# Four passes of a graph network: the 16 comparisons that build a selection matrix become one broadcast comparison, and 16 attention products become one call

## The chip, the cores and the metric

The kernel runs on one core of a Trainium2 chip. The metric is the device time of one execution in microseconds (us). The engines are named as the profile names them: PE is TensorE (matmuls; PEld its weight loads), DVE is VectorE, ACT is ScalarE, POOL is GpSimd, SP is SyncE. POOL does almost no arithmetic here: it issues the indirect DMAs (gathers and scatters of rows by an index in SBUF), and the profile counts the issuing of each as a busy POOL instruction, `DMA_INDIRECT`.

## What is computed

Four layers on a graph of 12,500 nodes with 128 features and 200,000 edges sorted by target; after each, `x = layernorm(x + layer(x))`. Cut to what matters here:

```
L0: msg = gelu(bn(x[src]) @ W1 + b1); mean of msg per target   -> dense layer
L1: msg = relu(concat(x[src], ef) @ Wn1 + bn1) @ Wn2 + bn2     -> sum per target
    with ef = (relu(edge_attr @ We1 + be1) @ We2 + be2) * sigmoid(edge_weight @ Wt + bt)
L2: two graph convolutions, each a sum over edges of dinv-scaled rows of h[src]
L3: attention: alpha = softmax of a score per target and head;
    out = sum over edges of alpha[:, head] * v[src]            -> dense layer
```

## The kernel before

Edges are cut into tiles of 128 (one edge per partition), 1,568 tiles, which are worked on in halves of 16 tiles (`HB = 16`): a pass has `NPASS = 49` turns of a loop with two halves each (`s` = 0 or 1, two sets of buffers), 98 halves. The passes that the change touches, in the order of time:

- `scatter_pass` (L0): edges sorted by target are added up by source, so POOL issues a scatter with add for each tile (L1507, `acc<-to_add,idx_buf`).
- `message_pass` (L1): works in groups of 4 tiles (`GT = 4`, 392 groups); POOL gathers 8 tiles at a time (L1699, `m_got`).
- `edge_pass`, twice, as E2 and E3 (L2): POOL gathers the 16 tiles of a half (L1263, `E_got`).
- `attention_pass` (L3): POOL gathers the 16 tiles of a half (L2024, `a_got`).

In all of them PE adds up the edges of a tile that have the same target by a matmul with a selection matrix: `onehot[e, r] = (rank[e] == r)`, 128 x 128, where `rank` is the number of the edge's target within its tile. DVE builds it from `iota_run` (0 to 127 in every partition, float32) and the tile's ranks (one number per partition), with one `tensor_scalar` comparison for each tile (L1277, L1388, L1820, L2041). In the scatter pass a second matrix, `same` (L1396), says which edges of a tile have the same source; its input is a transposed row of sources in PSUM. `earlier` (L1400) is `same` times a triangle, 16 tiles in one call. In the attention pass DVE multiplies the gathered values by the weight of their head, one call for each tile (L2074, `a_msg`).

Each engine runs its own program, ordered by hand; they meet at semaphores. In an edge pass, for a half: POOL waits until DVE has copied the indices (L1273) and then issues 16 gathers; PE waits for all 16 and for `onehot`, and does 16 matmuls; ACT copies them out of PSUM; SP stores them. DVE starts a half of the next turn when PE has finished the same half of this one:

```
dve.wait_ge(sums_ready[s].sem, sums_ready[s].at(4 * i))
nc.vector.tensor_copy(idx_buf[:, s, :], src_T[:, halves(i, s)]).then_inc(idx_ready[s].sem, 1)
```

so that it builds the matrices of a half while POOL gathers the other half. In the attention pass DVE waits for the gathers of a half, works out the scores, makes `a_msg` once ACT has brought the weights, copies the next indices (L2081), and goes on at once to the next half's ranks and `onehot` (L2039, L2041). In the message pass a step of DVE is: add the gathered rows to a product in PSUM (L1810), make `ef` (L1816), the four comparisons (L1820), a copy out of PSUM (L1827).

Of the kernel before, what the change touches and what calls it, by code (L numbers as in the profile page):

```python
# [5 lines left out]
ALU = mybir.AluOpType  # L6
# [4 lines left out]
N, F, E = 12500, 128, 200000  # L11
H, HD, KINDS, EC = 4, 32, 3, 64
# [6 lines left out]
TE = 128  # L19
FULL, REM = E // TE, E % TE  # L20
HB = 16
# [54 lines left out]
def build(nc, a, out, ctx):  # L76
# [38 lines left out]
    iota_run = sb("iota_run", [128, 128])  # L115
# [17 lines left out]
    rank_buf = sb("rank_buf", [128, 2, HB])  # L133
# [4 lines left out]
    def bank(n, k=1):  # L138
        return ps[:, n * 512:(n + k) * 512]
# [1109 lines left out]
    def edge_pass(name, tab_in):  # L1249
        buf = ExitStack()  # L1250
        got = sb(name + "_got", [TE, 2, HB, F], at=buf)
        onehot = sb(name + "_onehot", [TE, 2, HB, TE], at=buf)
        sums = sb(name + "_sums", [TE, 2, HB, F], at=buf)
        with nc.Block() as block:
            @block.gpsimd
            def _(pool):
                with pool.Fori(0, NPASS) as i:
                    for s in range(2):

                        pool.wait_ge(idx_ready[s].sem, idx_ready[s].at(i + 1))  # L1260
                        pool.sem_inc(pause.sem, 1)
                        for t in range(HB):
                            nc.gpsimd.indirect_dma_start(got[:, s, t, :], None, tab_in, bass.IndirectOffsetOnAxis(  # L1263
                                ap=idx_buf[:, s, t:t + 1], axis=0)).then_inc(gathered[s].sem, 16)

            @block.vector
            def _(dve):
                with dve.Fori(0, NPASS) as i:
                    for s in range(2):

                        dve.wait_ge(sums_ready[s].sem, sums_ready[s].at(4 * i))
                        dve.sem_inc(pause.sem, 1)
                        nc.vector.tensor_copy(idx_buf[:, s, :], src_T[:, halves(i, s)]).then_inc(idx_ready[s].sem, 1)  # L1273
                        nc.vector.tensor_copy(rank_buf[:, s, :], rank_T[:, halves(i, s)]).then_inc(dve_chain.sem, 1)
                        dve.wait_ge(dve_chain.sem, dve_chain.at(2 * i + s + 1))
                        for t in range(HB):
                            ins = nc.vector.tensor_scalar(onehot[:, s, t, :], iota_run[:, :], rank_buf[:, s, t:t + 1],  # L1277
                                                          None, ALU.is_equal)
                        ins.then_inc(onehot_ready[s].sem, 1)

            @block.tensor
            def _(pe):
                with pe.Fori(0, NPASS) as i:
                    for s in range(2):
                        pe.wait_ge(onehot_ready[s].sem, onehot_ready[s].at(i + 1))
                        pe.wait_ge(gathered[s].sem, gathered[s].at(16 * HB * (i + 1)))

                        pe.wait_ge(evacuated[s].sem, evacuated[s].at(4 * i))
                        for t in range(HB):
                            b = bank(4 * s + t // 4)  # L1290
                            ins = nc.tensor.matmul(b[:, (t % 4) * F:(t % 4 + 1) * F], onehot[:, s, t, :], got[:, s, t, :],  # L1291
                                                   start=True, stop=True)
                            if t % 4 == 3:
                                ins.then_inc(sums_ready[s].sem, 1)

            @block.scalar
            def _(act):
                with act.Fori(0, NPASS) as i:
                    for s in range(2):

                        act.wait_ge(stored[s].sem, stored[s].at(16 * i))
                        for q in range(4):
                            act.wait_ge(sums_ready[s].sem, sums_ready[s].at(4 * i + q + 1))
                            nc.scalar.activation(sums[:, s, 4 * q:4 * q + 4, :].rearrange("p t f -> p (t f)"),  # L1304
                                                 bank(4 * s + q), ACT.Copy).then_inc(evacuated[s].sem, 1)

            @block.sync
            def _(sp):
                with sp.Fori(0, NPASS) as i:
                    for s in range(2):  # L1310
                        sp.wait_ge(evacuated[s].sem, evacuated[s].at(4 * (i + 1)))
                        sp.dma_start(run_view[:, halves(i, s), :], sums[:, s, :, :]).then_inc(stored[s].sem, 16)
                for s in range(2):
                    sp.wait_ge(stored[s].sem, stored[s].at(16 * NPASS))
        for s in range(2):
            idx_ready[s].close(NPASS)
            onehot_ready[s].close(NPASS)
            gathered[s].close(16 * HB * NPASS)
            sums_ready[s].close(4 * NPASS)
            evacuated[s].close(4 * NPASS)  # L1320
            stored[s].close(16 * NPASS)
        dve_chain.close(2 * NPASS)
        buf.close()
# [6 lines left out]
    def scatter_pass():  # L1330
# [32 lines left out]
        with nc.Block() as block:  # L1363
# [10 lines left out]
            def _(dve):  # L1374
                PER = 4
                with dve.Fori(0, NPASS) as i:
                    for s in range(2):
# [6 lines left out]
                        nc.vector.tensor_copy(rank_buf[:, s, :], rank_T[:, halves(i, s)]).then_inc(dve_chain.sem, 1)  # L1384
                        ch.n += 1
                        dve.wait_ge(dve_chain.sem, dve_chain.at(PER * n + 1))
                        for t in range(HB):
                            nc.vector.tensor_scalar(onehot[:, s, t, :], iota_run[:, :], rank_buf[:, s, t:t + 1], None,  # L1388
                                                    ALU.is_equal)
                        dve.wait_ge(src_ready.sem, src_ready.at(n + 1))  # L1390
                        for q in range(4):

                            dve.wait_ge(spread.sem, spread.at(4 * n + q + 1))
                            dve.sem_inc(pause.sem, 1)
                            for t in range(4 * q, 4 * q + 4):
                                ins = nc.vector.tensor_scalar(same[:, s, t, :], bank(4 + q % 2)[:, (t % 4) * TE:(t % 4 + 1) * TE],  # L1396
                                                              src_f[:, s, t:t + 1], None, ALU.is_equal)
                            ins.then_inc(spread_read.sem, 1)
                        dve.wait_ge(spread_read.sem, spread_read.at(4 * (n + 1)))
                        nc.vector.tensor_tensor(earlier[:, s, :, :], same[:, s, :, :],  # L1400
                                                tri[:, :].unsqueeze(1).to_broadcast([TE, HB, TE]), ALU.mult
# [195 lines left out]
    GT, GROUPS = 4, NT // 4  # L1597
# [7 lines left out]
    def message_pass(tab_in):  # L1605
# [85 lines left out]
        with nc.Block() as block:  # L1691
# [93 lines left out]
            def _(dve):  # L1785
# [6 lines left out]
                def step(i, u):  # L1792
# [18 lines left out]
                    if there(i, u, 2):  # L1811
                        g, r = group(i, u, 2)
                        wait(dve, c["ef_ready"], g + 1)
                        wait(dve, c["gate_out"], g + 1)
                        wait(dve, c["z_ready"], g - 1)
                        nc.vector.scalar_tensor_tensor(ef[:, r % 2, :], bank(3), m["be2"][:, 0:1], gate[:, r % 4, :],  # L1816
                                                       ALU.add, ALU.mult).then_inc(c["ef_out"].sem, 1)
                        wait(dve, sums_ready[0], g - 7)
                        for t in range(GT):
                            ins = nc.vector.tensor_scalar(onehot[:, r, t, :], iota_run[:, :],  # L1820
                                                          rank4[:, r // 2, (r % 2) * GT + t:(r % 2) * GT + t + 1], None, ALU.is_equal)
                        ins.then_inc(onehot_ready[0].sem, 1)
                    if there(i, u, 0):
                        g, r = group(i, u, 0)
                        wait(dve, c["ea_turned"], g + 1)
# [171 lines left out]
    def attention_pass(kd_T, kind_T):  # L1997
# [18 lines left out]
        with nc.Block() as block:  # L2016
# [11 lines left out]
            def _(dve):  # L2028
# [3 lines left out]
                with dve.Fori(0, NPASS) as i:  # L2032
                    for s in range(2):
# [3 lines left out]
                        dve.wait_ge(sums_ready[s].sem, sums_ready[s].at(8 * i))  # L2037
                        dve.sem_inc(pause.sem, 1)
                        ch.link(nc.vector.tensor_copy(rank_buf[:, s, :], rank_T[:, halves(i, s)]))  # L2039
                        for t in range(HB):  # L2040
                            ins = nc.vector.tensor_scalar(onehot[:, s, t, :], iota_run[:, :], rank_buf[:, s, t:t + 1],  # L2041
                                                          None, ALU.is_equal)
                        ins.then_inc(onehot_ready[s].sem, 1)
                        dve.wait_ge(gathered[s].sem, gathered[s].at(16 * HB * (i + 1)))
                        dve.sem_inc(pause.sem, 1)

# [23 lines left out]

                        dve.wait_ge(c["ef_out"].sem, c["ef_out"].at(n + 1))
                        dve.sem_inc(pause.sem, 1)
                        for t in range(HB):
                            ins = nc.vector.tensor_tensor(  # L2074
                                msg[:, s, t, 0:F].rearrange("p (h d) -> p h d", h=H), got[:, s, t, 0:F].rearrange("p (h d) -> p h d", h=H),
                                msg[:, s, t, F:F + H].unsqueeze(2).to_broadcast([TE, H, HD]), ALU.mult)
                        ins.then_inc(c["msg_out"].sem, 1)
                        dve.wait_ge(c["msg_out"].sem, c["msg_out"].at(n + 1))
                        dve.sem_inc(pause.sem, 1)

# [287 lines left out]
```

## Time and profile before

| what | value |
|---|---|
| time, median of 3 runs | 13,387.71 us (13,376.58 to 13,388.66) |
| span of the profiled execution | 13,377.1 us |
| busy in the span: POOL, PE, DVE, ACT | 9,508.1, 5,440.8, 4,749.7, 2,793.9 us |
| scatter pass, first to last scatter issued | 570.3 to 3,567.5 us |
| message pass, first to last gather issued | 3,968.4 to 5,928.4 us |
| both edge passes, first to last gather issued | 6,220.5 to 10,454.1 us (a node stage lies between them) |
| attention pass, first to last gather issued | 10,932.8 to 13,026.8 us |

The span runs from the first to the last instruction of the profiled execution, which has no time beside it; the table's first row is of other executions. The five passes follow one another, and the rest of the time lies in node stages between them, which the change doesn't touch.

### The profile page before, as it was taken

Reading aid. Unit: us, or ns where it says so; the run is one execution under the profiler, and the core shown is the slowest. Engines: PE = TensorE matmul, PEld = TensorE weight load, DVE = VectorE, ACT = ScalarE, POOL = GpSimd, SP = SyncE. Lnnn points to the kernel's source line nnn. Section 1 sums busy time; section 2 is a strip of 40 time slices with the busy share of each in tenths; the row PEclk is TensorE's granted clock in tenths of the full one; section 3 lists DMA queues with packets and bytes.
Section 4 is the critical chain, followed back from the end, with each engine's and each line's share of the span. In section 5 each row is a group of like instructions: output and inputs, shape, how many; then the busy total and the mean of one; then the engine's idle time right before and its main releaser. Section 6 shows DMA issues by size and latency. Waiting matters only on the chain. (4 is left out here: it accounts for less than half of the span.)

```text
span 13377.1 us, 137598 instructions
## 1 busy us (share of the span) xinstructions
PE 5440.8 (41%) x30584; PEld 4351.2 (33%) x30584; DVE 4749.7 (36%) x17649; ACT 2793.9 (21%) x4944; POOL 9508.1 (71%) x8658
## 2 busy tenths in 40 slices
PE   0333333333249999974222322232322223333333
PEld 0223233333235555544222222222222222322222
DVE  5233333333246555544111111211111344444445
ACT  4111111111125444431111110011111002222221
POOL 4688888888517777766777776677777657777774
PEclk6666666666669999986666665666666556666665
DMA  4555555555434444443333333333333323333332
GB/s 130 104 70 70 70 70 70 70 70 69 81 114 139 130 134 134 131 116 107 102 105 102 105 102 96 95 105 102 105 102 105 99 82 109 109 108 111 109 105 70
DMA packets 1084637, 1339.69 MB, mean 100 GB/s; under 512 B 421635, under 2 KB 892898, under 8 KB 1034398
## 3 DMA queue, kind: packets, MB, share of 16 engines
q0 software_dynamic: 485344, 579.87, 23.1%
q1 hardware_dynamic: 451982, 689.85, 14.7%
q10 hardware_dynamic: 147248, 69.27, 2.1%
q8 instruction: 23, 0.38, 0.0%
q14 instruction: 40, 0.33, 0.0%
HBM read 711.48 MB, written 626.02 MB: 100 GB/s over the span
## 5 line engine op out<-in xcount | busy, mean ns | idle before, releaser
L1263 POOL DMA_INDIRECT E_got<-table,idx_buf x3136 | 2966.1, 946 | 1084.0 <-issue 975.0
L1507 POOL DMA_INDIRECT acc<-to_add,idx_buf x1568 | 2521.4, 1608 | 499.0 <-issue 289.0
L1291 PE MATMUL ps<-E_got,E_onehot 128*128 128x128 f32 x6272 | 1172.4, 373 | 2837.4 <-DMA E_got<-table,idx_buf 2837.4
L1699 POOL DMA_INDIRECT m_got<-table,idx x1568 | 1483.6, 946 | 876.7 <-issue 474.2
L1291 PEld LDWEIGHTS ps<-E_got,E_onehot 128*128 128x128 f32 x6272 | 1136.0, 285 | 2873.8 <-issue 2873.8
L2024 POOL DMA_INDIRECT a_got<-table,idx_buf x1568 | 1579.4, 1007 | 571.8 <-issue 512.7
L1304 ACT ACTIVATE E_sums<-ps 128x512 f32<-128x512 f32 x784 | 468.0, 597 | 3552.0 <-PE ps L1291 3552.0
L1273 DVE COPY idx_buf<-src_T 128x16 int32 x196 | 40.7, 208 | 3192.7 <-PE ps L1291 3177.0
L1442 PE MATMUL ps<-same,s_onehot 128*128 128x128 bf16 x1568 | 235.0, 304 | 1534.2 <-ACT counts L1471 1533.3
L2109 PE MATMUL ps<-a_msg,a_onehot 128*128 128x136 f32 x3136 | 610.5, 369 | 456.3 <-DVE a_msg L2074 408.6
L2109 PEld LDWEIGHTS ps<-a_msg,a_onehot 128*128 128x128 f32 x3136 | 563.9, 268 | 500.7 <-issue 426.5
L1471 ACT ACTIVATE counts<-ps 128x512 f32<-128x512 f32 x392 | 234.1, 597 | 2251.5 <-DMA acc<-to_add,idx_buf 2123.1
L1442 PEld LDWEIGHTS ps<-same,s_onehot 128*128 128x128 bf16 x1568 | 166.3, 137 | 1570.4 <-ACT counts L1471 1556.4
L1277 DVE TENSOR_SCALAR E_onehot<-iota_run,rank_buf 128x128 f32<-128x128 f32 x3136 | 667.2, 309 | 7.2
L1456 PE MATMUL ps<-rows_in,counts 128*128 128x132 f32 x3136 | 634.5, 364 | 3.2
L1456 PEld LDWEIGHTS ps<-rows_in,counts 128*128 128x128 f32 x3136 | 566.6, 266 | 22.3 <-ACT to_add L1487 22.3
L1396 DVE TENSOR_SCALAR same<-ps,src_f 128x128 bf16<-128x128 f32 x1568 | 414.2, 342 | 431.1 <-PE ps L1427 431.1
L1810 DVE TENSOR_TENSOR m_got<-m_got,ps 128x512 f32<-128x512 f32 x392 | 269.4, 687 | 756.2 <-DMA m_got<-table,idx 546.3
L1411 DVE CAST idx_buf<-spare 128x16 int32<-128x16 f32 x98 | 17.1, 174 | 1441.4 <-DMA acc<-to_add,idx_buf 1440.8
L1711 PE MATMUL ps<-m_got,m_onehot 128*128 128x128 f32 x3136 | 455.6, 289 | 74.8 <-ACT m_got L1769 64.9
L2128 ACT ACTIVATE a_sums<-ps 128x272 f32<-128x272 f32 x784 | 311.3, 397 | 755.4 <-PE ps L2109 736.5
L1732 PE MATMUL ps<-ea_T,w_We 64*128 64x512 f32 x784 | 442.8, 645 | 0.2 <-DVE ea_T L1827 0.2
(370 smaller groups left out, 10760.1 us busy)
## 6 DMA issues: line engine op xcount, KB each, us to landing
runs<-E_sums SPq DMA_DIRECT2D x196, 1024.0 KB
runs<-a_sums SPq DMA_DIRECT2D x98, 1088.0 KB
runs<-m_sums SPq DMA_DIRECT2D x98, 1024.0 KB
rows_in<-by_run ACTq DMA_DIRECT2D x800, 64.0 KB
rows_in<-by_run SPq DMA_DIRECT2D x784, 64.0 KB
E_got<-table,idx_buf POOLq DMA_INDIRECT x3136
ea<-edge_attr SPq DMA_DIRECT2D x97, 512.0 KB
L_parts<-acc SPq DMA_DIRECT2D x40, 644.5 KB
```

Of the source, the lines that this page charges most:

```text
L1263: nc.gpsimd.indirect_dma_start(got[:, s, t, :], None, tab_in, bass.IndirectOffsetOnAxis(ap=idx_buf[:, s, t:t + 1], axis=0)).then_inc(gathe ...
L1277: ins = nc.vector.tensor_scalar(onehot[:, s, t, :], iota_run[:, :], rank_buf[:, s, t:t + 1], None, ALU.is_equal)
L1291: ins = nc.tensor.matmul(b[:, (t % 4) * F:(t % 4 + 1) * F], onehot[:, s, t, :], got[:, s, t, :], start=True, stop=True)
L1304: nc.scalar.activation(sums[:, s, 4 * q:4 * q + 4, :].rearrange("p t f -> p (t f)"), bank(4 * s + q), ACT.Copy).then_inc(evacuated[s].sem, 1)
L1396: ins = nc.vector.tensor_scalar(same[:, s, t, :], bank(4 + q % 2)[:, (t % 4) * TE:(t % 4 + 1) * TE], src_f[:, s, t:t + 1], None, ALU.is_equal)
L1456: ins = nc.tensor.matmul(b[:, (t % 2) * AW:(t % 2 + 1) * AW], counts[:, q % 2, t % 4, :], rows_in[:, s, t, :], start=True, stop=True)
L1507: nc.gpsimd.indirect_dma_start(acc[k], bass.IndirectOffsetOnAxis(ap=idx_buf[:, s, t:t + 1], axis=0), to_add[:, s, t, :], None, compute_op= ...
L1699: nc.gpsimd.indirect_dma_start(got[:, v, t, :], None, tab_in, bass.IndirectOffsetOnAxis(ap=idx4[:, v, t:t + 1], axis=0)).then_inc(gathered ...
L1711: ins = nc.tensor.matmul(bank(5 + r % 2)[:, t * F:(t + 1) * F], onehot[:, r, t, :], got[:, r // 2, (r % 2) * GT + t, :], start=True, stop= ...
L1732: nc.tensor.matmul(bank(2), m["We1"][:, :], ea_T[:, r % 2, :], start=True, stop=True).then_inc(c["hid_ready"].sem, 1)
L2024: nc.gpsimd.indirect_dma_start(got[:, s, t, :], None, table3, bass.IndirectOffsetOnAxis(ap=idx_buf[:, s, t:t + 1], axis=0)).then_inc(gathe ...
L2109: ins = nc.tensor.matmul(bank(4 + q % 4)[:, (t % 2) * RW:(t % 2 + 1) * RW], onehot[:, s, t, :], msg[:, s, t, :], start=True, stop=True)
```

## The change

The comparisons that build the selection matrices of 16 tiles (of 4 in the message pass) become one `tensor_tensor` comparison, in which `iota_run` is repeated for every tile and each rank is repeated along its row of 128. For `same`, 4 tiles are compared in one call, since a PSUM bank holds 4. The attention products of 16 tiles become one call. Semaphores and the order of everything else stay as they are.

```diff
@@ edge_pass (the same edit in attention_pass, and in scatter_pass with a bf16 result) @@
-for t in range(HB):
-    ins = nc.vector.tensor_scalar(onehot[:, s, t, :], iota_run[:, :], rank_buf[:, s, t:t + 1],
-                                  None, ALU.is_equal)
-ins.then_inc(onehot_ready[s].sem, 1)
+nc.vector.tensor_tensor(onehot[:, s, :, :], iota_run[:, :].unsqueeze(1).to_broadcast([TE, HB, TE]),
+                        rank_buf[:, s, :].unsqueeze(2).to_broadcast([TE, HB, TE]), ALU.is_equal
+                        ).then_inc(onehot_ready[s].sem, 1)
@@ scatter_pass, same: four times, q = 0 to 3 @@
-for t in range(4 * q, 4 * q + 4):
-    ins = nc.vector.tensor_scalar(same[:, s, t, :], bank(4 + q % 2)[:, (t % 4) * TE:(t % 4 + 1) * TE],
-                                  src_f[:, s, t:t + 1], None, ALU.is_equal)
-ins.then_inc(spread_read.sem, 1)
+nc.vector.tensor_tensor(same[:, s, 4 * q:4 * q + 4, :], bank(4 + q % 2).rearrange("p (t e) -> p t e", t=4),
+                        src_f[:, s, 4 * q:4 * q + 4].unsqueeze(2).to_broadcast([TE, 4, TE]), ALU.is_equal
+                        ).then_inc(spread_read.sem, 1)
@@ message_pass @@
-for t in range(GT):
-    ins = nc.vector.tensor_scalar(onehot[:, r, t, :], iota_run[:, :],
-                                  rank4[:, r // 2, (r % 2) * GT + t:(r % 2) * GT + t + 1], None, ALU.is_equal)
-ins.then_inc(onehot_ready[0].sem, 1)
+nc.vector.tensor_tensor(onehot[:, r, :, :], iota_run[:, :].unsqueeze(1).to_broadcast([TE, GT, TE]),
+                        rank4[:, r // 2, (r % 2) * GT:(r % 2 + 1) * GT].unsqueeze(2).to_broadcast([TE, GT, TE]),
+                        ALU.is_equal).then_inc(onehot_ready[0].sem, 1)
@@ attention_pass, products @@
-for t in range(HB):
-    ins = nc.vector.tensor_tensor(
-        msg[:, s, t, 0:F].rearrange("p (h d) -> p h d", h=H), got[:, s, t, 0:F].rearrange("p (h d) -> p h d", h=H),
-        msg[:, s, t, F:F + H].unsqueeze(2).to_broadcast([TE, H, HD]), ALU.mult)
-ins.then_inc(c["msg_out"].sem, 1)
+nc.vector.tensor_tensor(
+    msg[:, s, :, 0:F].rearrange("p t (h d) -> p t h d", h=H), got[:, s, :, 0:F].rearrange("p t (h d) -> p t h d", h=H),
+    msg[:, s, :, F:F + H].unsqueeze(3).to_broadcast([TE, HB, H, HD]), ALU.mult).then_inc(c["msg_out"].sem, 1)
```

## Rows read from the trace of the kernel before

**Rows 1.** The page's head: span, then busy time, share and instructions by engine.

```profile
span 13377.1 us, 137598 instructions
PE 5440.8 (41%) x30584; PEld 4351.2 (33%) x30584; DVE 4749.7 (36%) x17649; ACT 2793.9 (21%) x4944; POOL 9508.1 (71%) x8658
```

**Rows 2.** POOL's groups: count | busy us, mean ns | idle before, by releaser.

```profile
L1263 POOL DMA_INDIRECT E_got<-table,idx_buf x3136 | 2966.1, 946 | 1084.0 <-issue 975.0 <-DVE idx_buf L1273 109.1
L1507 POOL DMA_INDIRECT acc<-to_add,idx_buf x1568 | 2521.4, 1608 | 499.0 <-issue 289.0 <-DMA acc<-to_add,idx_buf 186.7 <-ACT to_add L1487 23.3
L2024 POOL DMA_INDIRECT a_got<-table,idx_buf x1568 | 1579.4, 1007 | 571.8 <-issue 512.7 <-DVE idx_buf L2031 56.3 <-DVE idx_buf L2081 2.7
L1699 POOL DMA_INDIRECT m_got<-table,idx x1568 | 1483.6, 946 | 876.7 <-issue 474.2 <-DVE idx L1790 402.5
```

**Rows 3.** The same four lines by themselves: ns min/median/max, first and last start.

```profile
L1263 POOL DMA_INDIRECT E_got<-table,idx_buf x3136: 942/944/1104, 6220.5 to 10454.1; - x196
L1507 POOL DMA_INDIRECT acc<-to_add,idx_buf x1568: 1552/1561/2613, 570.3 to 3567.5; - x196
L2024 POOL DMA_INDIRECT a_got<-table,idx_buf x1568: 942/945/2743, 10932.8 to 13026.8; - x196
L1699 POOL DMA_INDIRECT m_got<-table,idx x1568: 944/945/1014, 3968.4 to 5928.4; - x196
```

**Rows 4.** Timeline, scatter pass: start us, duration us, engine, line [idle before <-releaser].

```profile
2019.13 1.23 DVE L1400 TENSOR_TENSOR earlier<-same,tri 128x2048 bf16<-128x2048 bf16 x1
2019.53 2.25 POOL L1507 DMA_INDIRECT acc<-to_add,idx_buf  x1 [0.30 <-DMA acc<-to_add,idx_buf]
```

**Rows 5.** Timeline, attention pass: products, then the comparisons of the next half.

```profile
12033.32 3.32 DVE L2074 TENSOR_TENSOR a_msg<-a_got,a_msg 128x128 f32<-128x128 f32 x16 [1.39 <-ACT a_msg L2121]
12033.80 1.04 POOL L2024 DMA_INDIRECT a_got<-table,idx_buf  x1 [0.30 <-issue]
12035.14 2.32 POOL L2024 DMA_INDIRECT a_got<-table,idx_buf  x1 [0.30 <-issue]
...
12037.50 3.41 DVE L2041 TENSOR_SCALAR a_onehot<-iota_run,rank_buf 128x128 f32<-128x128 f32 x16
12037.77 0.94 POOL L2024 DMA_INDIRECT a_got<-table,idx_buf  x1 [0.30 <-issue]
```

**Rows 6.** Timeline, edge pass: the comparisons of one half beside the gathers.

```profile
7018.06 3.48 DVE L1277 TENSOR_SCALAR E_onehot<-iota_run,rank_buf 128x128 f32<-128x128 f32 x16
...
7019.03 0.94 POOL L1263 DMA_INDIRECT E_got<-table,idx_buf  x1 [0.30 <-issue]
7020.28 0.94 POOL L1263 DMA_INDIRECT E_got<-table,idx_buf  x1 [0.30 <-issue]
```

**Rows 7.** DVE's groups by shape: count | busy us, mean ns | idle before.

```profile
L1277 DVE TENSOR_SCALAR E_onehot<-iota_run,rank_buf 128x128 f32<-128x128 f32 x3136 | 667.2, 309 | 7.2
L1396 DVE TENSOR_SCALAR same<-ps,src_f 128x128 bf16<-128x128 f32 x1568 | 414.2, 342 | 431.1 <-PE ps L1427 431.1
L1820 DVE TENSOR_SCALAR m_onehot<-iota_run,rank 128x128 f32<-128x128 f32 x1568 | 358.3, 309 | 0.0
L2074 DVE TENSOR_TENSOR a_msg<-a_got,a_msg 128x128 f32<-128x128 f32 x1568 | 327.1, 283 | 128.8 <-ACT a_msg L2121 128.8
L1810 DVE TENSOR_TENSOR m_got<-m_got,ps 128x512 f32<-128x512 f32 x392 | 269.4, 687 | 756.2 <-DMA m_got<-table,idx 546.3 <-PE ps L1719 209.0 <-DVE rank L1801 0.8
L1400 DVE TENSOR_TENSOR earlier<-same,tri 128x2048 bf16<-128x2048 bf16 x98 | 120.1, 1226 | 3.3
L2048 DVE TENSOR_TENSOR picked<-a_got,kind_T 128x64 f32<-128x64 f32 x294 | 58.0, 252 | 853.3 <-DMA a_got<-table,idx_buf 853.3
L812 DVE TENSOR_TENSOR L2a_agg<-L2a_agg,dinv 125x1280 f32<-125x1280 f32 x10 | 14.9, 1492 | 1.5 <-DVE L2a_agg L811 0.3
```

**Rows 8.** Stretches, message pass and E2: PE, PEld, DVE, ACT, POOL busy; PEclk, DMA, GB/s.

```profile
3968.00:5930.00 1962.00, 1888.44 (x9758) 1110.96 (x9758) 1141.73 (x3124) 978.35 (x1563) 1483.62 (x1568) 0.99 0.45 132
6220.00:8190.00 1970.00, 578.97 (x3088) 561.17 (x3089) 363.14 (x1762) 229.84 (x385) 1472.02 (x1556) 0.62 0.33 103
```

More of the change, by code:

```diff
@@ L1386, in _ @@
                         dve.wait_ge(dve_chain.sem, dve_chain.at(PER * n + 1))
-                        for t in range(HB):
-                            nc.vector.tensor_scalar(onehot[:, s, t, :], iota_run[:, :], rank_buf[:, s, t:t + 1], None,
-                                                    ALU.is_equal)
+                        nc.vector.tensor_tensor(onehot[:, s, :, :], iota_run[:, :].unsqueeze(1).to_broadcast([TE, HB, TE]),
+                                                rank_buf[:, s, :].unsqueeze(2).to_broadcast([TE, HB, TE]), ALU.is_equal)
                         dve.wait_ge(src_ready.sem, src_ready.at(n + 1))
@@ L2039, in _ @@
                         ch.link(nc.vector.tensor_copy(rank_buf[:, s, :], rank_T[:, halves(i, s)]))
[L2040 to L2043, printed above, removed]
+                        nc.vector.tensor_tensor(onehot[:, s, :, :], iota_run[:, :].unsqueeze(1).to_broadcast([TE, HB, TE]),
+                                                rank_buf[:, s, :].unsqueeze(2).to_broadcast([TE, HB, TE]), ALU.is_equal
+                                                ).then_inc(onehot_ready[s].sem, 1)
                         dve.wait_ge(gathered[s].sem, gathered[s].at(16 * HB * (i + 1)))
@@ L2072, in _ @@
                         dve.sem_inc(pause.sem, 1)
-                        for t in range(HB):
-                            ins = nc.vector.tensor_tensor(
-                                msg[:, s, t, 0:F].rearrange("p (h d) -> p h d", h=H), got[:, s, t, 0:F].rearrange("p (h d) -> p h d", h=H),
-                                msg[:, s, t, F:F + H].unsqueeze(2).to_broadcast([TE, H, HD]), ALU.mult)
-                        ins.then_inc(c["msg_out"].sem, 1)
+                        nc.vector.tensor_tensor(
+                            msg[:, s, :, 0:F].rearrange("p t (h d) -> p t h d", h=H), got[:, s, :, 0:F].rearrange("p t (h d) -> p t h d", h=H),
+                            msg[:, s, :, F:F + H].unsqueeze(3).to_broadcast([TE, HB, H, HD]), ALU.mult).then_inc(c["msg_out"].sem, 1)
                         dve.wait_ge(c["msg_out"].sem, c["msg_out"].at(n + 1))
```

## The prediction

> **What bounds the kernel now.** The page's head says that POOL is the busiest engine with 71% of the span, DVE has 36% [rows 1]. An average over stages proves little, so I read POOL's groups next. In each of the four kinds of pass its idle time before an indirect DMA is made up almost wholly of "issue", about 0.30 us each (474.2 us over 1,557 of the 1,568 gathers of the message pass, for instance): POOL waits for nobody and takes the next DMA as soon as it can. The larger waits for DVE (402.5 us in the message pass, 109.1 us in both edge passes) are mostly those before a pass's first gather [rows 2]. So a pass lasts as long as POOL needs: a gather takes 0.945 us and a scatter 1.561 us (medians [rows 3]), with the 0.30 us a period P of 1.25 and 1.86 us; 16 gathers make 20 us. DVE's work lies under that. What the change gives DVE is worth nothing in itself; what it does to POOL's DMAs is worth its full size.
>
> The same lines show that POOL's DMAs are not always 0.945 and 1.561 us long. Gathers of the edge and message passes have means within 2 ns of their medians, but scatters have a mean of 1,608 ns (47 over the median, maximum 2,613) and the attention pass's gathers 1,007 (62 over, maximum 2,743) [rows 2, 3]. That is 1,568 x 0.047 = 74 us and 1,568 x 0.062 = 97 us. The timeline shows what stretches them. In the scatter pass `earlier`, one DVE call with two SBUF inputs, runs from 2019.13 to 2020.36; the scatter that starts at 2019.53 takes 2.25 instead of 1.56 us [rows 4]. It ends 0.69 late, so it was held from 2019.67, 0.14 after its start, until `earlier` ended. In the attention pass the products (two SBUF inputs) end at 12036.64; the gather that starts at 12035.14 takes 2.32, which is 1.375 too long, so it was held from 12035.27, 0.13 after its start, to their end [rows 5]. The reading: about 0.13 us after its start an indirect DMA needs something that a DVE call with two SBUF inputs keeps until it ends. A call with one tensor in SBUF and one in PSUM doesn't do this: L1810 runs 392 times for 0.687 us among gathers whose maximum is 1,014 ns [rows 3, 7]. Nor do the comparisons that are now there: the gathers at 7019.03 and 7020.28 start inside 16 of them and take 0.94 each [rows 6].
>
> **The change part by part.** It replaces comparisons with one SBUF tensor by calls with two, `iota_run` and the ranks, in every pass where POOL sets the time.
>
> How long is such a call? Float32 `tensor_tensor` with a repeated operand takes 283 ns for 128 elements and 1,492 ns for 1,280 [rows 7], so 1.05 ns per element: 0.69 us for 512 and 2.30 us for 2,048. DVE saves by it: 16 comparisons take 667.2/196 = 3.40 us, 4 take 358.3/392 = 0.91, 16 of `same` 414.2/98 = 4.23 against 4 x 0.69, 16 products 327.1/98 = 3.34 [rows 7]. Together some 770 us less DVE time, which I cost at nothing: POOL's back-to-back DMAs cover it. If that cover went, at most these 770 us would count. `same` has one input in PSUM, so its new form, like L1810, is costed at nothing for POOL too.
>
> What does one call cost POOL? If a call of length D falls on POOL's period P without regard to phase, the first DMA whose moment lies inside is held to the call's end: on average D - P/2 when D is above P, and D²/(2P) when it is below. Bounds of one call from the same rows: D - P and D when D is above P, zero and D when below. One hold is all, since the next DMA's moment comes a period later.
>
> - Edge passes, 196 calls of 2.30: 196 x (2.30 - 0.625) = 328 us (206 to 451). At 7018.06 the call would last to 7020.36 and hold the gather of 7019.03 for 1.2 us [rows 6].
> - Scatter pass, 98 calls of 2.30 on P = 1.86: 98 x (2.30 - 0.93) = 134 (43 to 225).
> - Message pass, 392 calls of 0.69: 392 x 0.69²/2.5 = 75 (0 to 270). POOL is back to back here too, and PE is close behind (busy 1,888 of 1,962 us [rows 8]); PE waits for gathers, so it doesn't add to this.
> - Attention pass, comparisons: here the phase is known. The call starts 0.86 us after the products end [rows 5]. The gather that they held goes on for 0.945 - 0.13 = 0.82, the next starts 0.30 later and needs its moment at 1.25, inside the call, which ends at 0.86 + 2.30 = 3.16. So it waits 1.9 us: 98 x 1.9 = 187 (103 to 225).
> - Attention pass, products: 16 small calls hold POOL for 97 us now, since some gathers get through between two of them (the one at 12033.80 takes only 1.04 [rows 5]). One call has no seams: 98 x (2.30 - 0.625) = 164, which is 67 more (0 to 128).
> - `earlier` stays, but starts about 1.5 us sooner as `same` shrinks. It costs 74 us now; at no particular phase 98 x 1.226²/3.73 = 40, so 34 less (74 less to 46 more).
>
> The sum is 328 + 134 + 75 + 187 + 67 - 34 = 757 us. The profiled execution has a span of 13,377 us and no time of its own beside it; the median of the runs shown is 13,388, and I add to that: **14,145 us**.
>
> The removed comparisons weigh nothing in this sum: in the edge passes all stretching together is 3,136 x 2 ns = 6 us [rows 2, 3]. The Trainium skill, page "SBUF — State Buffer", section "SBUF: two separate sides", describes a port pair that VectorE and GpSimd share, locked for a whole instruction both by a VectorE operation with two SBUF inputs and by one in a two-port mode, as it says of float32 SBUF copies. If that held for the removed comparisons as well, each (3.40/16 = 0.21 us) would hold a DMA for 0.11 us on average, some 138 us over all passes are paid already, and the sum would be 619 us, a time of 14,007. The two gathers of 0.94 us inside such a row of comparisons speak against that half of the rule, and the held ones for the other half [rows 4 to 6].
>
> **The rivals.**
>
> *The train holds POOL, not the call.* What holds a DMA would be many small calls in a row, of which one large call makes one short wait. Then the products' 97 us go and nothing comes: 13,388 - 97 = 13,291, faster. It turns at 97/784 = 0.12 us for each of the 784 new comparison calls in SBUF. For it: the gather at 12035.14 was held over several products [rows 5]. Against it: `earlier` is one call and holds a scatter to its end [rows 4]. Chance 0.05.
>
> *The repeated operands are read slowly.* For reads that hop at each element the row of `picked` shows 252 ns for 64 elements, where 283 - 64 x 1.05 = 216 is the even rate: 0.56 ns per element more [rows 7]. Then D is 3.45 and 0.98 us for the comparisons, and the terms are 554 + 247 + 151 + 299 + 67 - 34 = 1,284: 14,672. Against it: products and L812 have a repeated operand too and run at the even rate [rows 7]. Chance 0.05. The Trainium skill, "Vector Engine (DVE) Microarchitecture Reference", section 5.2, says that a port keeps its full rate only on runs of two or more neighbouring words, which a repeated rank isn't; the products' row speaks against that here.
>
> *PE becomes the bound of the message pass.* Its granted clock is 0.99 there, and 0.62 in E2, where PE is busy for 579 of 1,970 us and idles in between [rows 8]. If PE's new pauses of half a microsecond brought the clock down, its 1,888 us would grow by up to 0.99/0.62, to 3,015; the pass would gain up to 1,053 in place of 75: up to 15,123. Against it: PE is busy for 96% of the pass now and would still be for 93%. Chance 0.03.
>
> **How the numbers follow.** The forecast has 0.85; 0.02 are left for what I don't see. Its terms' bounds add up to 278 and 1,345 us, but six terms don't all miss to one side; I take 490 to 1,030, which is 13,880 to 14,420, and leave out the ends and the rivals, about 2 in 10. A measurement of this kernel can tell about 0.2%, 27 us, from no change. Faster by more: 0.05, from the first rival; within: 0.02; slower: 0.93.
>
> **What would show it.** After: gathers in the edge passes with a median still near 0.945 but a mean near 1.05 us and a maximum near 3.2, scatters' mean near 1.67, the attention pass's near 1.17, the message pass's near 0.99; one long DMA beside each new comparison, ending 0.82 us (1.43 for a scatter) after it. Comparison calls of 2.30 and 0.69 us, `same` of 0.69, DVE's busy time down by some 770 us while the span grows. I would be wrong if the means stay at the medians (first rival), if the calls are longer than 2.4 us (second), if PEclk falls in the message pass (third), or if the calls sit at phases other than these, above all the short ones of the message pass, which a shift of 0.1 us takes from holding a gather to missing it.

## The result and the profile after

The changed kernel takes 13,905 us (median of 4, 13,898 to 13,910) against 13,384 us for the kernel before on the same chip: a ratio of 1.039 (95% interval 1.038 to 1.041), slower. The forecast was 14,145 us, with a range of 13,880 to 14,420. The direction and the cause were right; the sum of 757 us was too large by 236, and the time lies only 25 us above the lower end of the range.

The head of the page after, to set beside [rows 1]: DVE lost 764 us, as forecast, and POOL's busy time grew by 546.

```profile
span 13908.7 us, 127896 instructions
PE 5342.2 (38%) x30584; PEld 4265.8 (31%) x30584; DVE 3985.5 (29%) x7947; ACT 2778.5 (20%) x4944; POOL 10053.9 (72%) x8658
```

POOL's groups after, to set beside [rows 2]: the count is the same, the means are not.

```profile
L1263 POOL DMA_INDIRECT E_got<-table,idx_buf x3136 | 3286.9, 1048 | 1083.7 <-issue 977.5 <-DVE idx_buf L1273 106.3
L1504 POOL DMA_INDIRECT acc<-to_add,idx_buf x1568 | 2565.1, 1636 | 499.0 <-issue 278.4 <-DMA acc<-to_add,idx_buf 181.2 <-ACT to_add L1484 39.4
L2020 POOL DMA_INDIRECT a_got<-table,idx_buf x1568 | 1752.3, 1118 | 557.4 <-issue 501.1 <-DVE idx_buf L2027 56.3
L1696 POOL DMA_INDIRECT m_got<-table,idx x1568 | 1491.3, 951 | 878.4 <-issue 473.9 <-DVE idx L1787 404.5
```

Mean by mean the passes gained: the edge passes 3,136 x (1,048 - 946) ns = 320 us, the scatter pass 1,568 x 28 = 44, the attention pass 1,568 x 111 = 174, the message pass 1,568 x 5 = 8. That is 546 us; with 14 us less idle time in the attention pass it is the 531.6 us by which the span grew. The medians stay at 944 to 947 and 1,561 ns; what grew are the maxima (edge passes: 1,104 to 3,055 ns):

```profile
L1263 POOL DMA_INDIRECT E_got<-table,idx_buf x3136: 942/944/3055, 6274.6 to 10827.8; - x196
L2020 POOL DMA_INDIRECT a_got<-table,idx_buf x1568: 942/947/2998, 11306.5 to 13559.0; - x196
```

The new calls last as forecast (2.30 and 0.69 us), here in DVE's groups after, to set beside [rows 7]:

```profile
L1276 DVE TENSOR_TENSOR E_onehot<-iota_run,rank_buf 128x2048 f32<-128x2048 f32 x196 | 449.3, 2292 | 6.8
L1816 DVE TENSOR_TENSOR m_onehot<-iota_run,rank 128x512 f32<-128x512 f32 x392 | 268.3, 684 | 0.0
L1393 DVE TENSOR_TENSOR same<-ps,src_f 128x512 bf16<-128x512 f32 x392 | 252.5, 685 | 514.3 <-PE ps L1424 514.3
L2068 DVE TENSOR_TENSOR a_msg<-a_got,a_msg 128x2048 f32<-128x2048 f32 x98 | 224.6, 2291 | 129.0 <-ACT a_msg L2114 129.0
```

The timeline of an edge pass after shows one hold (rows of DVE and POOL). The call ends at 7027.40; the gather that started in it ends at 7028.23, 0.83 later, as forecast (0.82). Compare [rows 6].

```profile
7025.11 2.29 DVE L1276 TENSOR_TENSOR E_onehot<-iota_run,rank_buf 128x2048 f32<-128x2048 f32 x1
7025.65 2.58 POOL L1263 DMA_INDIRECT E_got<-table,idx_buf  x1 [0.30 <-issue]
7028.53 0.95 POOL L1263 DMA_INDIRECT E_got<-table,idx_buf  x1 [0.30 <-issue]
```

The attention pass after, two halves in a row, to set beside [rows 5]: products, then comparisons, and the gathers among them.

```profile
12509.01 2.29 DVE L2068 TENSOR_TENSOR a_msg<-a_got,a_msg 128x2048 f32<-128x2048 f32 x1 [1.27 <-ACT a_msg L2114]
12510.12 2.00 POOL L2020 DMA_INDIRECT a_got<-table,idx_buf  x1 [0.30 <-issue]
...
12512.43 0.94 POOL L2020 DMA_INDIRECT a_got<-table,idx_buf  x1 [0.30 <-issue]
12512.47 2.29 DVE L2036 TENSOR_TENSOR a_onehot<-iota_run,rank_buf 128x2048 f32<-128x2048 f32 x1
...
12513.67 1.91 POOL L2020 DMA_INDIRECT a_got<-table,idx_buf  x1 [0.30 <-issue]
...
12531.17 2.29 DVE L2068 TENSOR_TENSOR a_msg<-a_got,a_msg 128x2048 f32<-128x2048 f32 x1 [1.27 <-ACT a_msg L2114]
12532.27 2.01 POOL L2020 DMA_INDIRECT a_got<-table,idx_buf  x1 [0.30 <-issue]
...
12534.32 2.29 DVE L2036 TENSOR_TENSOR a_onehot<-iota_run,rank_buf 128x2048 f32<-128x2048 f32 x1
12534.59 2.85 POOL L2020 DMA_INDIRECT a_got<-table,idx_buf  x1 [0.30 <-issue]
```

In the second half the comparison starts 0.86 us after the products end and holds the next gather for 1.9, as forecast. In the first it starts 1.17 after them: the gather at 12512.43 has started 0.04 us ahead of it, so it reaches its moment 0.09 us into the call, and yet goes free; the one behind it is held for 0.97 only. The two kinds alternate through the pass (49 and 48 of 97).

The message pass after: the calls are there, and hold almost nothing. The gather of 5001.35 reaches its moment 0.03 us into the call of 5001.45; held to the call's end it would have taken 0.65 us longer, but it takes 0.95. The call of 5005.39 starts behind the moment of one gather and ends, at 5006.07, ahead of the next.

```profile
5001.35 0.95 POOL L1696 DMA_INDIRECT m_got<-table,idx  x1 [0.30 <-issue]
...
5001.45 0.68 DVE L1816 TENSOR_TENSOR m_onehot<-iota_run,rank 128x512 f32<-128x512 f32 x1
...
5005.10 0.94 POOL L1696 DMA_INDIRECT m_got<-table,idx  x1 [0.30 <-issue]
5005.39 0.68 DVE L1816 TENSOR_TENSOR m_onehot<-iota_run,rank 128x512 f32<-128x512 f32 x1
...
5006.35 0.95 POOL L1696 DMA_INDIRECT m_got<-table,idx  x1 [0.30 <-issue]
```

### The profile page after: what moved, and what is told of

It is laid out like the page before. It is cut to its first block and busy times, and to the rows that moved or that the text cites. A ratio compares the mean times of both kernels' runs of the same rounds, so it can differ in the third digit from the quotient of the medians.

```text
span 13908.7 us, 127896 instructions
## 1 busy us (share of the span) xinstructions
PE 5342.2 (38%) x30584; PEld 4265.8 (31%) x30584; DVE 3985.5 (29%) x7947; ACT 2778.5 (20%) x4944; POOL 10053.9 (72%) x8658
## 5 line engine op out<-in xcount | busy, mean ns | idle before, releaser
L1263 POOL DMA_INDIRECT E_got<-table,idx_buf x3136 | 3286.9, 1048 | 1083.7 <-issue 977.5
L1504 POOL DMA_INDIRECT acc<-to_add,idx_buf x1568 | 2565.1, 1636 | 499.0 <-issue 278.4
L1290 PE MATMUL ps<-E_got,E_onehot 128*128 128x128 f32 x6272 | 1134.7, 364 | 3195.5 <-DMA E_got<-table,idx_buf 3195.5
L2020 POOL DMA_INDIRECT a_got<-table,idx_buf x1568 | 1752.3, 1118 | 557.4 <-issue 501.1
L1290 PEld LDWEIGHTS ps<-E_got,E_onehot 128*128 128x128 f32 x6272 | 1098.4, 276 | 3232.0 <-issue 3232.0
L1453 PE MATMUL ps<-rows_in,counts 128*128 128x132 f32 x3136 | 588.6, 345 | 4.9
L1453 PEld LDWEIGHTS ps<-rows_in,counts 128*128 128x128 f32 x3136 | 523.6, 249 | 24.1 <-ACT to_add L1484 24.1
L1276 DVE TENSOR_TENSOR E_onehot<-iota_run,rank_buf 128x2048 f32<-128x2048 f32 x196 | 449.3, 2292 | 6.8
L2087 PE MATMUL ps<-ident,score 128*64 128x128 f32 x98 | 38.4, 392 | 1048.5 <-DVE score L2052 1048.5
```

Of the source, the lines that this page charges most:

```text
L1276: nc.vector.tensor_tensor(onehot[:, s, :, :], iota_run[:, :].unsqueeze(1).to_broadcast([TE, HB, TE]), rank_buf[:, s, :].unsqueeze(2).to_br ...
L1453: ins = nc.tensor.matmul(b[:, (t % 2) * AW:(t % 2 + 1) * AW], counts[:, q % 2, t % 4, :], rows_in[:, s, t, :], start=True, stop=True)
L1504: nc.gpsimd.indirect_dma_start(acc[k], bass.IndirectOffsetOnAxis(ap=idx_buf[:, s, t:t + 1], axis=0), to_add[:, s, t, :], None, compute_op= ...
L2020: nc.gpsimd.indirect_dma_start(got[:, s, t, :], None, table3, bass.IndirectOffsetOnAxis(ap=idx_buf[:, s, t:t + 1], axis=0)).then_inc(gathe ...
```

## The experiments

Nine kernels, each timed beside the kernel before on the same chip (13,374 to 13,396 us, by the chip).

**1. The edge passes alone.** The kernel before with the change's first hunk only:

```diff
@@ edge_pass @@
-for t in range(HB):
-    ins = nc.vector.tensor_scalar(onehot[:, s, t, :], iota_run[:, :], rank_buf[:, s, t:t + 1], None, ALU.is_equal)
+nc.vector.tensor_tensor(onehot[:, s, :, :], iota_run..., rank_buf..., ALU.is_equal)
```

> The kernel before with the broadcast comparison in the two edge passes alone. Theory (a DVE call with two SBUF tensors holds the indirect DMA that needs its moment during it, and the terms of the passes add up without touching each other): the edge passes' gathers go from a mean of 946 to about 1,048 ns, as in the changed kernel, +321 us in all, and the other passes stay as before: 13,384 + 321 = 13,705 us. Rival (the whole kernel's slowing is a matter of the five passes together, such as more DMA waits in all): the edge passes' mean stays well below 1,048 ns and the time below 13,600 us.

13,703 us, +325, ratio 1.024 (1.022 to 1.025); the gathers' mean is 1,049 ns:

```profile
L1263 POOL DMA_INDIRECT E_got<-table,idx_buf x3136 | 3289.8, 1049 | 1084.2 <-issue 976.8 <-DVE idx_buf L1273 107.4
```

The largest term stands by itself: 325 us alone, 320 us within the changed kernel.

**2. The same calls, one input in PSUM.** The changed kernel; in the scatter and attention passes the row 0 to 127 lies in a free bank:

```diff
-... iota_run[:, :].unsqueeze(1).to_broadcast([TE, HB, TE]),
+... bank(2)[:, 0:TE].unsqueeze(1).to_broadcast([TE, HB, TE]),   (bank(6) in scatter_pass)
```

> The changed kernel, in which the row 0 to 127 of the comparisons of the scatter and attention passes is read from a free PSUM bank; same number, length and output of the calls, one SBUF tensor in place of two. Theory (two SBUF tensors hold POOL): the calls still take about 2.3 us, no scatter or gather is stretched beside them, so 105 us of the scatter pass and 141 us of the attention pass go: 13,905 - 246 = 13,659 us, give or take 50 for other phases of the products and of the triangle call. Rival (any long DVE call that fills 2,048 columns of SBUF holds POOL, whatever it reads): the stretched DMAs stay, 13,905 us.

13,724 us, 181 less than the changed kernel. The calls are as long as before, and no scatter or gather is stretched beside them any more; the scatters' mean falls from 1,636 to 1,594, the attention gathers' from 1,118 to 1,035:

```profile
L2046 DVE TENSOR_TENSOR a_onehot<-ps,rank_buf 128x2048 f32<-128x2048 f32 x98 | 224.6, 2292 | 3.4
L1391 DVE TENSOR_TENSOR s_onehot<-ps,rank_buf 128x2048 bf16<-128x2048 f32 x98 | 224.6, 2291 | 3.8
```
```profile
L1509 POOL DMA_INDIRECT acc<-to_add,idx_buf x1568 | 2499.4, 1594 | 499.9 <-issue 354.4 <-DMA acc<-to_add,idx_buf 104.2 <-ACT to_add L1489 41.3
L2030 POOL DMA_INDIRECT a_got<-table,idx_buf x1568 | 1622.3, 1035 | 559.0 <-issue 502.1 <-DVE idx_buf L2037 56.9
L1701 POOL DMA_INDIRECT m_got<-table,idx x1568 | 1518.9, 969 | 876.0 <-issue 473.4 <-DVE idx L1792 402.6
```

Length, output and repeated operands are the same, so the rival falls: it is what the call reads. It gave 65 us less than expected and 15 less than the margin, since calls that were not changed came to lie at worse phases: the stretching beside the triangle call (`earlier`) went from 14 to 53 us, beside the products from 121 to 134, and the message pass's gathers from 951 to 969 ns, 28 us.

**3. The products alone, weights from PSUM.** The kernel before with

```diff
+nc.vector.tensor_tensor(msg[:, s, :, 0:F]..., got[:, s, :, 0:F]...,
+    bank(1)[:, 0:HT].rearrange("p (h t) -> p t h", h=H).unsqueeze(3).to_broadcast([TE, HB, H, HD]), ALU.mult)
```

> The kernel before with the attention products alone changed: one call for 16 tiles, whose weights are read from the PSUM bank in which they arrive. Theory (two SBUF tensors hold POOL): nothing is left that holds the attention pass's gathers, their mean falls from 1,007 to about 947 ns, and the time by 93 us to 13,291. Rival (the number of SBUF tensors doesn't matter, the length of the call does): one call of 2.3 us holds one gather for 1.2 us on average as in the changed kernel, mean about 1,025 ns, and the time is 13,384 + 27 = 13,411 us.

13,282 us, -96, ratio 0.993 (0.991 to 0.994). The one call takes 2.29 us, and the attention gathers' mean is 951 ns against 1,007 [rows 2]:

```profile
L2024 POOL DMA_INDIRECT a_got<-table,idx_buf x1568 | 1491.8, 951 | 567.4 <-issue 502.3 <-DVE idx_buf L2031 56.3 <-DVE idx_buf L2080 8.8
```

**4 and 5. The message pass's comparison, moved.** The changed kernel with the comparison behind the copy of `ea_T`, and one small copy ahead of it (first run) or four (second):

```diff
 nc.vector.tensor_copy(ea_T[:, r % 2, :], bank(0)[0:EC, :]).then_inc(c["ea_out"].sem, 1)
+for k in range(4):   (first run: one)
+    nc.vector.tensor_copy(later[:, r, k, :], iota_run[:, :])
+nc.vector.tensor_tensor(onehot[:, r, :, :], ...)   (moved down from behind ef)
```

> The changed kernel, in which the message pass's comparison comes after the copy out of PSUM and one small copy that stands in for a delay, so about 0.95 us later; nothing else is changed. Theory (the message pass came off with 8 us because its short calls lie between the moments of the gathers, which is a matter of phase alone): moved by 0.95 us they fall on a moment, hold a gather for 0.3 to 0.5 us on average, and the message pass gains 90 to 200 us: 13,990 to 14,100 us. Rival (a short call of 0.69 us doesn't hold, or the pass has slack that takes the stalls up): it stays at 13,905 us, within 20.

First run: 13,918 us, +13 over the changed kernel, gathers' mean 964 ns: the theory's number missed. The move was 0.74 us, and most calls ended at most 0.1 us past a gather's moment. Of the 28 us of stretching, 17 lie in 37 gathers that had started 0.4 to 0.8 us ahead of a call.

> As the run with the message pass's comparison moved behind the copy, but with four small copies ahead of it in place of one. In that run the move came to 0.74 us and not 0.95, and the call ended 0.04 us short of a gather's moment or up to 0.1 us past it. Theory (phase): 0.3 to 0.4 us later it ends about 0.45 us past the moment in at least one group of two, so 60 to 160 us of stretching: 13,960 to 14,060 us. Rival (short calls don't hold, or the pass makes up for it): 13,918, within 20.

Second run: 14,074 us, +168 over the changed kernel (+157 when each is taken against the kernel before on its own chip), a little above the bounds; the message gathers' mean went from 951 to 1,031 ns, 125 us, and the attention pass, not changed, added about 28. One hold of it:

```profile
5712.36 0.67 DVE L1824 COPY later<-iota_run 128x128 f32<-128x128 f32 x4
5712.95 1.50 POOL L1697 DMA_INDIRECT m_got<-table,idx  x1 [0.30 <-issue]
5712.95 0.67 DVE L1826 TENSOR_TENSOR m_onehot<-iota_run,rank 128x512 f32<-128x512 f32 x1
```

The second run shows that the pass has no slack: it lasted longer by what its gathers were stretched. It doesn't show that the call's place alone makes the cost. In it, 184 gathers started up to 0.4 us ahead of a comparison, and all were held, which is 114 of its 131 us; in the changed kernel 333 started so, and none was. What differs there is what DVE does just ahead of the call: four copies between SBUF tensors, as the copy that holds gathers in run 7. How much is theirs and how much is the place's, these runs don't tell.

**6. Sixteen small calls in place of one.** The kernel before, edge passes:

```diff
-    ins = nc.vector.tensor_scalar(onehot[:, s, t, :], iota_run[:, :], rank_buf[:, s, t:t + 1], None, ALU.is_equal)
+    ins = nc.vector.tensor_tensor(onehot[:, s, t, :], iota_run[:, :], rank_buf[:, s, t:t + 1].to_broadcast([TE, TE]), ALU.is_equal)
```

> The kernel before with the comparisons of the edge passes as 16 tensor_tensor calls of 128 columns each, two SBUF tensors, in place of 16 tensor_scalar calls. Theory (the two SBUF tensors hold POOL, and a gather may get through between two calls): as with the 16 products of before, about 1 us of stretching in each of 196 halves, +150 to +300 us: 13,535 to 13,685. Rival (a row of calls never lets a gather through, so its whole length of 3.4 us counts): 196 x (3.4 - 0.6) = 550 us, 13,930. Rival (the length of the single call is what matters, so 0.2 us calls hold nothing to speak of): below 60 us, under 13,445.

13,563 us, +168; mean 1,003 ns, 3,136 x 57 = 179 us. Two SBUF tensors hold in small calls too, but seams let gathers through: 179 us for 3.3 us of calls, 320 for one of 2.29.

**7 and 8. One SBUF tensor, but long.** The kernel before, with one more DVE call in each half of the edge passes, ahead of the comparisons:

```diff
+nc.vector.tensor_copy(spare[:, :], plain[:, :])     (2,048 float32 columns; run 7)
+nc.vector.tensor_scalar(spare[:, :], plain[:, :], rank_buf[:, s, 0:1], None, ALU.is_equal)     (run 8)
```

> The kernel before; in the edge passes DVE also copies 2,048 float32 columns from SBUF to SBUF ahead of the comparisons of each half, to a tile that nobody reads. Theory from the trace (only two SBUF tensors hold POOL; one SBUF source doesn't, as the comparisons of before): no gather is stretched beside the copy, mean 946 ns, 13,384 us. Rival (the Trainium skill's rule that a copy of this kind, in a two-port mode, locks the port pair too): the copy takes about 1.15 to 1.25 us and holds one gather for 0.5 to 0.7 us in most of 196 halves, 100 to 140 us more, mean about 980 ns, 13,484 to 13,524 us.

13,541 us, +146. Gathers' mean 989 ns, 3,136 x 43 = 135 us: the theory as it stood falls. The rival's 100 to 140 us of stretching holds; the time is 17 us past its upper end.

```profile
L1269 POOL DMA_INDIRECT E_got<-table,idx_buf x3136 | 3102.1, 989 | 1091.2 <-issue 998.6 <-DVE idx_buf L1279 92.6
```

> As the run with a copy of 2,048 columns ahead of the comparisons of each half in the edge passes, with a tensor_scalar comparison of 2,048 columns against one rank per partition in its place (one call, one SBUF tensor; its result is read by nobody). The copy took 1.29 us and cost 139 us of stretched gathers, so one SBUF tensor can hold POOL. Theory (what holds POOL is the second port, taken by a second tensor or by a copy that moves two columns a cycle; a comparison with a rank per partition moves one a cycle, as the 0.21 us of those with 128 columns suggests): it takes about 2.3 us and no gather is stretched, mean 946 ns, 13,395 us. Rival (it goes at the copy's rate and holds as the copy does; the comparisons of before were only too short to show it): about 1.3 us each, mean near 989 ns, 13,530 us.

13,524 us, +150, mean 989 ns again. The comparison with one rank per partition takes 1.35 us for 2,048 columns, 0.66 ns each, where two SBUF tensors take 1.1, and it holds the gather of 7005.52 by 0.61 us:

```profile
L1282 DVE TENSOR_SCALAR E_spare<-E_plain,rank_buf 128x2048 f32<-128x2048 f32 x196 | 264.6, 1350 | 7.0
```
```profile
7004.89 1.38 DVE L1282 TENSOR_SCALAR E_spare<-E_plain,rank_buf 128x2048 f32<-128x2048 f32 x1
7005.52 1.56 POOL L1269 DMA_INDIRECT E_got<-table,idx_buf  x1 [0.30 <-issue]
```

My second theory (one column a cycle, no hold) falls too. The rule that the prediction set against the trace, in the Trainium skill's page "SBUF — State Buffer", section "SBUF: two separate sides", names VectorE operations with two SBUF inputs and those in a two-port mode. These two runs agree with its second half (135 us each), if their 0.63 and 0.66 ns a column are such a mode, which no run here shows by itself. The comparisons of before are the same operation as run 8's; at 128 columns they cost at most 6 us.

**9. A faster kernel.** The kernel before with run 3's products, `same` in four calls, and the triangle of `earlier` read from PSUM:

```diff
-nc.vector.tensor_tensor(earlier[:, s, :, :], same[:, s, :, :], tri[:, :].unsqueeze(1)..., ALU.mult)
+nc.vector.tensor_tensor(earlier[:, s, :, :], same[:, s, :, :], bank(6)[:, 0:TE].unsqueeze(1)..., ALU.mult)
```

> A version for the best time: the kernel before with its comparisons per tile, the products as one call with the weights read from PSUM, same as four calls from PSUM, and the triangle of the call named earlier read from PSUM, so that no long DVE call beside POOL's indirect DMAs has two SBUF tensors. Theory: the attention pass loses 93 us and the scatter pass 74 us of stretching, 13,384 - 167 = 13,217 us; scatters' mean 1,561 ns although the triangle call takes 2.3 us in place of 1.23. Rival (DVE's calls from PSUM, which are longer, become a wait for POOL or PE): no better than the products alone, 13,282 us.

13,220 us where 13,217 was expected, ratio 0.987 (0.985 to 0.988): 175 us less than the kernel before, and less than the changed one. `earlier` takes 2.29 us in place of 1.23 and yet holds nothing:

```profile
L1404 DVE TENSOR_TENSOR earlier<-same,ps 128x2048 bf16<-128x2048 bf16 x98 | 224.1, 2286 | 3.4
```
```profile
L1511 POOL DMA_INDIRECT acc<-to_add,idx_buf x1568 | 2445.7, 1560 | 499.9 <-DMA acc<-to_add,idx_buf 236.8 <-issue 232.8 <-ACT to_add L1491 30.3
L2028 POOL DMA_INDIRECT a_got<-table,idx_buf x1568 | 1488.0, 949 | 571.2 <-issue 502.7 <-DVE idx_buf L2035 56.3 <-DVE idx_buf L2084 12.2
```

## Why the prediction was right, and where it missed

- **POOL sets the passes, DVE's savings are worth nothing**: right. 764 us less DVE time came with 531.6 us more span.
- **A call with two SBUF tensors holds an indirect DMA to its end**: right, and shown by runs 1, 2, 3 and 9. The first rival (the train holds, not the call) is out by run 1; the second (slow repeated operands) by the call's 2.29 us; the third by the message pass's granted clock, which stayed at 0.99.
- **Which DMAs a call holds: the step that failed.** The prediction holds the first DMA whose moment, 0.13 us after its start, lies inside the call. Counted over every call and DMA of the trace after, with the starts that they really had, this gives 351 us for the edge passes, 105 and 27 for the scatter pass's comparisons and `earlier`, 103 for the message pass, and 201 and 121 for the attention pass's comparisons and products: about 907 us. Measured were 322, 106, 14, 8, 141 and 121, which is 712. The difference of 195 us is the larger part of the 236. It comes from 237 DMAs that reached their moment in about the first 0.16 us of a call and went free, as the gathers of 5001.35 and 12512.43 did (where the next DMA was held in place of such a one, it was for less). Those that reached it later were all held to the call's end. So a call that starts less than about 0.16 us before the moment doesn't catch the DMA. Random phases are a smaller miss in the sum: 907 us less what was paid before (74 and 97) is 736, against the forecast's 757.
- **Edge passes, 328 us**: 320, in part by luck. At the phases that the calls had, the prediction's rule gives 23 us more, and the gathers that weren't caught take 29 off.
- **Scatter pass, 134 and -34**: together 44 in place of 100. The random phase was the wrong average for the comparisons, whose mean hold is 1.08 us and not 1.37. `earlier` stretches its scatters by 14 us where it was put at 40 and 76 were measured before; about half of that miss is phase, and half are scatters that weren't caught.
- **Message pass, 75 us**: 8. It isn't the phase that failed, as by the prediction's rule the calls cost 103 us where they lie; 154 gathers reached their moment in the first 0.16 us of a call. The prediction had named these short calls as the ones most open to a miss.
- **Attention pass, 187 and 67**: 174 together in place of 254. The comparisons hold for 49 x 1.9 + 49 x 0.97 = 141 us. To take the 0.86 us of one timeline for all halves was one error: every second time DVE passes the loop's turn and starts at 1.17. By the prediction's rule those halves would have cost more, 2.2 us each; they cost 0.97, because the gather wasn't caught. The two starts stand in the trace of before as well (49 near 0.86 and 48 near 1.20), here one half ahead of [rows 5], 12015.17 to 12016.37. The products hold for 121 us where 164 were put; that is phase.

```profile
12011.85 3.32 DVE L2074 TENSOR_TENSOR a_msg<-a_got,a_msg 128x128 f32<-128x128 f32 x16 [1.26 <-ACT a_msg L2121]
...
12016.29 0.95 POOL L2024 DMA_INDIRECT a_got<-table,idx_buf  x1 [0.30 <-issue]
12016.37 3.42 DVE L2041 TENSOR_SCALAR a_onehot<-iota_run,rank_buf 128x128 f32<-128x128 f32 x16
```

- **The range**: it was narrowed because six terms don't all miss to one side. All six did, and four of them share the step that failed; that the time lies inside by 25 us is partly luck.
- **The removed comparisons hold nothing**: right by their 6 us, but not by kind. The two gathers of 0.94 us showed only that 128 columns are too few to matter; runs 7 and 8 show that such calls hold when they are long.

## What to carry to other kernels

Where POOL's indirect DMAs run back to back, a long VectorE call with two SBUF tensors costs their time, although fewer instructions and less VectorE time look like a gain; read one of the inputs from PSUM, or leave the call in short pieces of the one-tensor kind. When a cost depends on two engines' phases, overlay the new call on the old timeline over the whole pass, both halves of the loop, and find out first which DMAs a call catches: laid on the old starts, the message pass's calls come to 103 us by the prediction's rule, and to 9 when the gathers that reach their moment in the first 0.16 us are left out (an estimate from the trace of before). Keep the bounds wide where the call is shorter than the period, and where several terms rest on one reading.

## What was not expected of the hardware

The copy of run 7 holds even a gather that started before it: the gather of 7042.72 takes 1.68 us, although the copy starts 0.33 us later, and ends 0.12 us after the copy (7044.28). A call with two SBUF tensors let such gathers go (12512.43 above). So the copy blocks a second point late in the DMA: of the 196 gathers held in run 7, 109 end about 0.82 us after the copy and 87 end 0.12 after it. What that point is, the runs don't tell. The copy itself takes up to 1.49 us in place of 1.23 when it starts 0.5 to 0.8 us behind a gather's start, and at no other phase, so it seems to wait for POOL too.

```profile
7042.72 1.68 POOL L1269 DMA_INDIRECT E_got<-table,idx_buf  x1 [0.30 <-issue]
...
7043.05 1.23 DVE L1282 COPY E_spare<-E_plain 128x2048 f32<-128x2048 f32 x1
```
